# Routed token rows placed in per-expert regions of memory during attention, and loaded as contiguous runs

## The chip, the cores and the metric

The kernel runs on one core of one Trainium2 chip. The time is the device time of one execution in microseconds. The core has a matrix engine (TensorE, PE in the rows, with its weight loads as PEld), a vector engine (VectorE, DVE), a scalar engine (ScalarE, ACT), GpSimd (POOL) and SyncE (SP), which here does nothing but issue transfers. The engines run their own instruction streams and meet only through semaphores. Transfers issued by SP go through one hardware queue (q1 in the profile), indirect transfers issued by POOL through a software queue (q0); both are carried out by the core's 16 DMA engines.

## The reference

One transformer layer on 4 sequences of 512 tokens with 512 features, in float32. Attention has 16 heads of 32 features, with rotary positions, a layer norm on queries and keys, and the fourth power of the scores in place of the exponential. The feed-forward part is a mixture of 16 experts, of which each token uses 4, and one shared expert:

```
x = x + attention(layernorm(x))                  # a = tril((q k^T)^4); a / sum(a) @ v; @ w_out
h = layernorm(x)                                 # 2048 rows of 512
scores = sigmoid(h @ gate_weight.T)              # 16 experts in 4 groups
sel    = top 4 experts inside the top 2 groups   # groups ranked by the sum of their 2 best biased scores
w      = scores[sel] / sum(scores[sel]) * 2.5
y      = sum over sel of  w * (silu(h @ gate_e.T) * (h @ up_e.T)) @ down_e.T      # 512 -> 256 -> 512
out    = x + y + the shared expert's result
```

## The kernel before

The work goes in three stages. **Attention** handles the four sequences one after the other, each in 16 iterations `i` (4 head groups times 4 key blocks). In an iteration PE makes scores, ACT squares them, DVE and ACT square them again into `s_p4`, POOL multiplies the diagonal block by the causal mask (line 851, four instructions per iteration), and PE multiplies by `v` and by ones (line 552). PE's product of iteration `i` waits for POOL's masks of `i`, and the scores of `i + 2` come behind that product in PE's order. In between lie the routing of the sequence before (DVE: `group_sums` at i = 1 to `choice_places` at i = 8, then `place_rows` at i = 9 to 12, lines 1102 and 1103, which builds one-hot matrices, and PE's `table` at i = 15, line 498), and the splitting of the experts' weights into two float16 halves. The normalised rows are stored as float16 pairs of 2048 bytes to `xn_scratch`, with the 16 routing weights of the token behind them.

**Shared tiles**: 16 tiles of 128 tokens go through the shared expert, and beside them the routing of the last sequence is done piece by piece (function `routing(t)`, one piece behind each tile). A tile is: PE transposes the rows (line 597), ACT copies them to `xgT`, PE makes gate and up (line 606, 12 matmuls), ACT and DVE make the hidden values with a scale per row, PE transposes them (line 616) and makes down (line 627), and DVE scales the result into `yy` (line 1358, for routed tiles line 1367). Tiles are software pipelined: PE in step `t` does gate and up of `t`, the hidden transposes of `t - 1`, the row transposes of `t + 1` and down of `t - 1`.

**Routed tiles**: 80 tiles (64 full ones' worth of rows, plus up to one partly filled tile for each expert). `find_tiles` and `find_rows` turn the table into a list `row_id` of 80 x 128 token rows and an `expert_id` for each tile. For each tile POOL gathers the 128 rows by an indirect transfer (`gather`, line 879), picks each row's weight for the tile's expert (`weight`, line 866), and later adds the 128 rows of `yy` to `out` by an indirect transfer that accumulates (`scatter`, line 885). A scatter-add may not overlap another one, so POOL waits on the semaphore `added` for the last one before it issues the next; the row numbers for it are first copied to `sidx` (line 875). `yy` has two buffers, so DVE's write of tile `t` (line 1367) waits for the scatter-add of tile `t - 2`. SP loads each tile's down weights (`wd`, line 394, 512 KB) when the down product two tiles earlier is done (`y_ps`). Gate and up weights of all 17 experts lie in SBUF (`arena`).

A tile's order number is a `Tile` object: `t.at(d)` is its number plus d, `t.par` its parity, `TB` = 16 is the first routed tile and `NT` = 96 the end.

## Time and profile before

| | before |
|---|---|
| median of 3 runs | 1276.25 us (1272.9 to 1276.81) |
| the profiled execution | 1273.38 us, span 1271.6 us |
| mean granted TensorE clock | 0.895 of full speed |
| busy share of the span | PE 79%, DVE 63%, ACT 41%, POOL 34% |
| attention, about 0 to 690 us; shared tiles, 690 to 788 us; routed tiles, 788 us to the end | |

The profile is one execution; its span is from the first to the last instruction, and the device time holds 1.8 us more. The busy shares are averages over three stages with different limits, so each stage is read by itself, from its own stretch. In a row of the timeline an instruction stands with its start, its length, its engine and line, what it writes and reads, and in brackets how long the engine was idle before it and who released it. "issue" there is idle time that no wait explains.

### The profile page before, as it was taken

How to read it: one execution, taken by the hardware profiler on the slowest of the kernel's cores; microseconds unless marked ns; L12 is line 12 of the kernel's file. 1: busy time of each engine (PE TensorE's matmuls, PEld its weight loads, DVE VectorE, ACT ScalarE, POOL GpSimd, SP SyncE). 2: the span in 40 equal slices, each digit the busy share in tenths (PEclk: the TensorE clock that was granted, in tenths of full speed). 3: DMA queues.
4: the chain of work that ended last, by engine and by line, in shares of the span. 5: the costliest groups of instructions: out<-in, count | busy, mean ns of one | idle time of the engine just before them, and what ended most of it. 6: DMA issues, size and time to landing. Idle time of an engine off the chain costs nothing. (4 is left out here: it accounts for less than half of the span.)

```text
span 1271.6 us, 21652 instructions
## 1 busy us (share of the span) xinstructions
PE 1004.2 (79%) x5786; PEld 474.0 (37%) x5787; DVE 803.1 (63%) x1709; ACT 516.5 (41%) x950; POOL 434.3 (34%) x670
## 2 busy tenths in 40 slices
PE   5956798576997559876777889888888878888883
PEld 2421245122443214451225445444444434434441
DVE  2867678688695895768874866455455445545542
ACT  2366424745146552246543333333333333333331
POOL 0035300445002441004530001455555555555552
PEclk9967899778997789877887889999999999989997
DMA  8014530234501337302435788778888778877884
GB/s 325 1 49 168 166 148 1 77 124 150 185 0 46 122 131 265 134 1 99 149 120 185 241 303 281 183 184 186 190 182 194 178 182 181 193 167 179 192 178 82
DMA packets 76791, 194.43 MB, mean 153 GB/s; under 512 B 9920, under 2 KB 11072, under 8 KB 75328
## 3 DMA queue, kind: packets, MB, share of 16 engines
q1 hardware_dynamic: 58816, 150.58, 34.2%
q0 software_dynamic: 17920, 43.26, 19.4%
q8 instruction: 17, 0.28, 0.1%
q14 instruction: 38, 0.31, 0.1%
HBM read 132.72 MB, written 61.10 MB: 152 GB/s over the span
## 5 line engine op out<-in xcount | busy, mean ns | idle before, releaser
L851 POOL TENSOR_TENSOR s_p<-s_p,c_causal 128x128 f32<-128x128 f32 x256 | 171.9, 698 | 483.9 <-DVE s_p L1188 479.9
L606 PE MATMUL bank<-arena,xgT 128*128 (+1 forms) x1152 | 284.8, 384 | 4.0 <-ACT xgT L815 3.1
L552 PE MATMUL bank<-s_p,vtok 128*32 128x128 f32 (+3 forms) x512 | 118.9, 590 | 102.1 <-DVE arena L1138 56.7
L462 PE MATMUL bank<-arena 128*128 128x512 f32 x384 | 172.9, 609 | 5.6 <-DVE arena L1158 3.6
L808 ACT ACTIVATE hT<-bank 128x512 f16<-128x512 f16 x96 | 57.3, 597 | 274.1 <-PE bank L616 274.1
L606 PEld LDWEIGHTS bank<-arena,xgT 128*128 128x128 f16 x1152 | 108.5, 99 | 131.0 <-issue 41.2
L627 PE MATMUL bank<-wd,hT 128*128 128x512 f16 x576 | 147.0, 393 | 0.7 <-ACT hT L808 0.7
L885 POOL DMA_INDIRECT out<-yy,sidx x80 | 128.6, 1607 | 46.0 <-issue 41.6
L1367 DVE TENSOR_SCALAR yy<-bank,hsc 128x512 f32<-128x512 f32 x80 | 60.0, 750 | 130.5 <-DMA out<-yy,sidx 122.5
L768 ACT ACTIVATE arena<-bank 128x512 f32<-128x512 f32 (+3 forms) x256 | 98.0, 436 | 100.8 <-PE bank L538 73.8
L815 ACT ACTIVATE xgT<-bank 128x1024 f16<-128x1024 f16 x96 | 98.2, 1023 | 82.1 <-PE bank L597 80.8
L597 PE MATMUL bank<-ident,xg 128*128 128x128 f16 x768 | 61.3, 225 | 66.0 <-DMA xg<-xn_scratch,gidx 66.0
L462 PEld LDWEIGHTS bank<-arena 128*128 128x128 f32 x384 | 73.9, 195 | 96.6 <-issue 96.5
L1188 DVE TENSOR_TENSOR s_p<-arena 128x512 f32<-128x512 f32 (+3 forms) x128 | 63.6, 524 | 63.5 <-ACT arena L768 59.9
L879 POOL DMA_INDIRECT xg<-xn_scratch,gidx x80 | 85.9, 1074 | 41.0 <-issue 40.2
L1327 DVE TENSOR_TENSOR hh<-sg,bank 128x256 f32<-128x256 f32 x96 | 40.3, 420 | 74.8 <-ACT sg L824 74.1
L552 PEld LDWEIGHTS bank<-s_p,vtok 128*32 128x32 f32 x512 | 26.5, 120 | 161.9 <-POOL s_p L851 95.0
L597 PEld LDWEIGHTS bank<-ident,xg 128*128 128x128 f16 x768 | 47.4, 100 | 105.6 <-DMA xg<-xn_scratch,gidx 98.6
L552 PE MATMUL bank<-s_p,ones 128*32 128x128 f32 (+3 forms) x512 | 81.4, 565 | 0.0
L1131 DVE SCALAR_TENSOR_TENSOR arena<-arena 128x768 f16<-128x768 f32 x68 | 77.0, 1133 | 0.0
L538 PE MATMUL bank<-arena 32*128 32x512 f16 (+3 forms) x768 | 57.8, 350 | 22.6 <-ACT arena L768 11.6
L627 PEld LDWEIGHTS bank<-wd,hT 128*128 128x128 f16 x576 | 54.0, 101 | 50.5 <-issue 6.6
(154 smaller groups left out, 1358.9 us busy)
## 6 DMA issues: line engine op xcount, KB each, us to landing
wd<-w_scratch SPq DMA_DIRECT2D x82, 512.0 KB, 4.2
arena<-w_experts SPq DMA_DIRECT2D x34, 768.0 KB, 5.9
w_scratch<-arena SPq DMA_DIRECT2D x34, 768.0 KB, 4.5
arena<-w_scratch SPq DMA_DIRECT2D x17, 1024.0 KB, 8.1
xin<-x SPq DMA_DIRECT2D x5, 1024.0 KB, 9.4
arena<-x SPq DMA_DIRECT2D x4, 1024.0 KB, 6.6
x_scratch<-arena SPq DMA_DIRECT2D x4, 1024.0 KB, 4.4
xn_scratch<-vtok SPq DMA_DIRECT2D x4, 1024.0 KB, 5.1
```

The costliest lines, as they stand in the source:

```text
L462: mm = pe.matmul(bank[w][:], xnT[:, c, m * P:m * P + P], wqkv[:, c, w * E:w * E + E], start=(c == 0), stop=(c == EC - 1))
L552: mm = pe.matmul(bank[6 + n][r, P * kb:N], w, s_p4[:, (i - 1) % 2, j, 0:N - P * kb], start=(kb == 0), stop=(kb == MB - 1), skip_group_chec ...
L597: mm = pe.transpose(oct16(bank[k])[:, c], xg[:, k, 0:E].bitcast(F16)[:, c * P:c * P + P], ident16[:])
L606: mm = pe.matmul(bank[2 + k][:], xgT[:, k, xh * EC + c, :], w, start=(c == 0 and xh + wh == 0), stop=(c == EC - 1 and xh == 1))
L627: mm = pe.matmul(bank[5 + k][:], hT[:, k, hh_ * FC + c, :], wd[:, k, wh, c, :], start=(c == 0 and hh_ + wh == 0), stop=(c == FC - 1 and hh ...
L768: act.activation(s_sq[:, j, 0:N - P * kb], bank[j][:, 0:N - P * kb], ACT.Square, scale=1.0 / (QS * QS)).then_inc(sq_done, 1)
L815: act.activation(xgT[:, k], oct16(bank[k]), ACT.Copy).then_inc(gT_sb, 1)
L851: pool.tensor_tensor(d, d, C["causal"][:], ALU.mult).then_inc(p4_masked, 1)
L879: pool.indirect_dma_start(out=xg[:, k], out_offset=None, in_=xn_dram, in_offset=bass.IndirectOffsetOnAxis(ap=gidx[:, k:k + 1], axis=0)).th ...
L885: pool.indirect_dma_start(out=out, out_offset=bass.IndirectOffsetOnAxis(ap=sidx[:, k:k + 1], axis=0), in_=yy[:, k], in_offset=None, comput ...
L1131: dve.scalar_tensor_tensor(out=halves[:, j, 1, a], in0=stage[:, j, a], scalar=WS, in1=halves[:, j, 0, a], op0=ALU.mult, op1=ALU.subtract). ...
L1188: dve.tensor_tensor(s_p4[:, i % 2, j, 0:N - P * kb], s2, s2, ALU.mult).then_inc(p4_done[0], 1)
```

## The change

The list of rows by table lookup and the gathers are gone. The routing now computes, for each of a token's four choices, a place in a region of its expert: region `e` begins at row `e * CAPR` of a new array `xs_scratch` of 36864 rows of 2056 bytes (512 words of the row, the token's number, the weight of that choice). During the attention of the next sequence (iterations 9 to 12) POOL writes the rows of the sequence before to their places: one round per choice, each of four indirect transfers of 128 rows, `place_rows(k)`. Between two rounds it writes the next choice's weights into the same buffer `xrow`, which it may do only when the four transfers of the round before have landed (`scattered`). The last sequence's rounds run beside the shared tiles, and after them 16 indirect transfers of `spare` rows fill the tail of each region. Rows that no token fills point to spare rows of `out`.

A routed tile is then a run of 128 consecutive rows: `find_tiles` computes its first row `row_off`, and SP loads it by an ordinary transfer (`load_rows`) into one of four buffers `xg`. POOL only takes the token numbers out of the loaded rows (`row_numbers`) and issues the scatter-adds, which still go one at a time. SP's load of tile `t` in the loop waits for `numbers`, that is for POOL's `row_numbers` of tile `t - 2`, which stands right ahead of the scatter-add of tile `t - 4`. DVE reads the weight from the loaded row. `place_rows` and `add_table` on DVE and `table` and the table lookups on PE are gone. `find_tiles` stands after shared tile 4 and no longer after 9 and 10. Four experts' weights, not five, are loaded early.

```diff
 def row_weights(b, k):  (POOL, new)
+                if k == 0:
+                    pool.wait_ge(places_ready, b + 1)
+                else:
+                    pool.wait_ge(scattered, b * (ROUND * TOPK) + k * ROUND)
+                pool.tensor_tensor(xrow[:, :, E + 1], w4[:, :, k], ones[:, 0:MB], ALU.mult).then_inc(tails, 1)
+            def place_rows(k):
+                for m in range(MB):
+                    pool.indirect_dma_start(out=xs_dram, out_offset=bass.IndirectOffsetOnAxis(
+                        ap=place_id[:, m, k:k + 1], axis=0), in_=xrow[:, m].bitcast(I32), in_offset=None).then_inc(scattered, 16)
+            def sequence(b, before):
                 for i in range(NG * MB):
+                    k = i - 9
+                    if before is not None and 0 <= k < TOPK:
+                        row_weights(before, k)
                     for j in range(HG):
...
                         pool.tensor_tensor(d, d, C["causal"][:], ALU.mult).then_inc(p4_masked, 1)
+                    if before is not None and 0 <= k < TOPK:
+                        place_rows(k)
...
+            for k in range(TOPK):
+                row_weights(B - 1, k)
+                pool.wait_ge(tails, (B - 1) * TOPK + (k + 1))
+                place_rows(k)
+            pool.wait_ge(ids_ready, 1)
+            for e in range(NX):
+                pool.indirect_dma_start(out=xs_dram, out_offset=bass.IndirectOffsetOnAxis(ap=spare_idx[:, e:e + 1], axis=0),
+                                        in_=spare[:].bitcast(I32), in_offset=None).then_inc(scattered, 16)
+            def row_numbers(t):
+                q = t.quarter
+                pool.tensor_tensor(sidx[:, q:q + 1], xg[:, q, E:E + 1].bitcast(I32), zero[:], ALU.add).then_inc(numbers, 1)
...
             def step(t):
-                weight_and_rows(t)
-                pool.wait_ge(y_sb, t.at(-3))
-                pool.wait_ge(added, t.at(-4 - TB) * 16)
-                scatter_numbers(t.plus(-3))
-                scatter(t.plus(-4))
+                k, n = t.par, t.plus(-TB)
+                others = n.uses(-1 if k == 0 else 0) * 16
+                pool.wait_ge(numbers, n.at(1))
+                if not t.below(TB + 2):
+                    pool.wait_ge(added[k], n.uses(-1) * 16)
+                if not t.is_(TB):
+                    pool.wait_ge(added[1 - k], others)
+                if not t.is_(NT - 2) and not t.is_(NT - 1):
+                    pool.wait_ge(rows_in[t.plus(2).quarter], t.plus(2).rounds() * 16)
+                pool.wait_ge(y_sb, t.at(1))
+                row_numbers(t.plus(2))
+                scatter(t)
 def load_rows(t):  (SP)
+                at = sp.value_load(row_off[0:1, bass.ds(t.at(-TB), 1)], min_val=0, max_val=XROWS - P)
+                if t.below(TB + 4):
+                    sp.wait_ge(h_ready, t.at(-3))
+                else:
+                    sp.wait_ge(numbers, t.at(-1 - TB))
+                sp.dma_start(xg[:, q].bitcast(I32), xs_dram[bass.ds(at, P), :]).then_inc(rows_in[q], 16)
...
+            def routed_step(t):
+                if not t.is_(NT - 2) and not t.is_(NT - 1):
+                    load_rows(t.plus(2))
+                load_down(t)
             sp.wait_ge(ids_ready, 1)
-            load_down(Tile(None, TB))
+            sp.wait_ge(spare_out, 16 * NX)
+            sp.wait_ge(scattered, 16 * (B * MB * TOPK + NX))
+            load_rows(Tile(None, TB))
+            load_rows(Tile(None, TB + 1))
...
-            tile_pairs(sp, TB + 2, NT, load_down)
+            tile_fours(sp, TB + 4, NT - 4, routed_step)
 find_tiles (DVE), its new part
+                tensor_tensor per_tile = (end[e] <= tile)        # 128 x 1280
+                tensor_reduce past = sum over e of per_tile
+                tensor_tensor per_tile = per_tile * nt[e]        # 128 x 1280
+                tensor_reduce rows = sum over e of per_tile
+                rows = (tile - rows) * 128 + past * CAPR         # three small instructions
+                expert_id = min(past + 1, 16);  row_off = rows
```

In the last part of this listing, from `find_tiles` on, the statements are written short.

How the instructions stand is shown at three places. First POOL's stream in attention, from the last mask of iteration 8 to the first of iteration 10. Before:

```order
L849 REGISTER_ALU
L851 TENSOR_TENSOR s_p<-s_p,c_causal 128x128 [waits p4_done_even]
L851 TENSOR_TENSOR s_p<-s_p,c_causal 128x128 [waits p4_done_odd]
L849 REGISTER_ALU
L851 TENSOR_TENSOR s_p<-s_p,c_causal 128x128 [waits p4_done_even]
L851 TENSOR_TENSOR s_p<-s_p,c_causal 128x128 [waits p4_done_odd]
```

The same place in the changed kernel:

```order
L835 TENSOR_TENSOR xrow<-w,ones 128x4 [waits places_ready]
L850 REGISTER_ALU
L854 TENSOR_TENSOR s_p<-s_p,c_causal 128x128 [waits p4_done_even]
L854 TENSOR_TENSOR s_p<-s_p,c_causal 128x128 [waits p4_done_odd]
L850 REGISTER_ALU
L854 TENSOR_TENSOR s_p<-s_p,c_causal 128x128 [waits p4_done_even]
L852 ISA [waits p4_done_odd]
L854 TENSOR_TENSOR s_p<-s_p,c_causal 128x128 [waits tails]
L840 DMA xs_scratch<-xrow,place_id 36864x514 x4
L834 ISA
L835 TENSOR_TENSOR xrow<-w,ones 128x4 [waits scattered]
L850 REGISTER_ALU
```

Between the masks of two iterations now stand four indirect transfers and an instruction that waits for all four to have landed; the masks of the next iteration stand behind it.

Second POOL's stream in the loop of the routed tiles, one tile. Before:

```order
L864 REGISTER_ALU [waits gT_ps]
L865 ISA [waits h_ready]
L865 TENSOR_LOAD expert_id
L866 COPY wr<-xg 128x1
L872 COPY gidx<-row_id 128x1
L879 DMA xg<-xn_scratch,gidx 128x544
L903 REGISTER_ALU [waits y_sb]
L875 REGISTER_ALU [waits added]
L875 COPY sidx<-row_id 128x1
L885 DMA out<-yy,sidx 2176x512
```

In the changed kernel (`added_even` and `added_odd` are the scatter-adds of even and odd tiles):

```order
L886 ISA [waits numbers]
L890 ISA [waits added_odd,added_even]
L891 REGISTER_ALU [waits rows_in2]
L873 TENSOR_TENSOR sidx<-xg,zero 128x1 [waits y_sb]
L877 DMA out<-yy,sidx 2176x512
```

The weight and the gather are gone from between two scatter-adds; the wait for the last scatter-add, one small instruction and the next scatter-add stay in this order.

Third SP's stream in the same loop, one tile. Before:

```order
L393 ISA [waits y_ps]
L393 TENSOR_LOAD expert_id
L394 ISA
L394 DMA wd<-w_scratch 128x2x1024
L392 REGISTER_ALU
```

In the changed kernel:

```order
L337 TENSOR_LOAD row_off
L337 ISA x2
L342 ISA [waits numbers]
L342 DMA xg<-xs_scratch 128x514
L392 REGISTER_ALU
L392 TENSOR_LOAD expert_id
L394 REGISTER_ALU
L395 ISA [waits y_ps]
L395 DMA wd<-w_scratch 128x2x1024
```

The load of the rows, with its wait for POOL's `numbers`, now stands ahead of each load of down weights on SP.

## Rows read from the trace of the kernel before

**Rows 1.** Busy time by stretch; columns: us, each engine's, PEclk, DMA share, GB/s.

```profile
830.00:1260.00 430.00, 357.64 (x2167) 171.77 (x2165) 213.92 (x585) 144.51 (x217) 235.52 (x361) 0.98 0.78 179
```

**Rows 2.** Waits from 830 to 1255 us; columns: total us, times, longest us.

```profile
DVE yy L1367 <- DMA out<-yy,sidx: 115.5, 69, 2.0
...
POOL sidx L875 <- DMA out<-yy,sidx: 82.8, 71, 3.0
```

**Rows 3.** The scatter-adds, line 885; issue in ns, then issue to landing.

```profile
L885 POOL DMA_INDIRECT out<-yy,sidx x80: 1571/1605/1793, 802.5 to 1264.1; - x80
...
DMA to landing us min/median/max: 4.4/4.9/6.7
```

**Rows 4.** Timeline of POOL, one ordinary period of the routed tiles.

```profile
1006.26 1.60 POOL L885 DMA_INDIRECT out<-yy,sidx  x1 [0.54 <-issue]
...
1011.24 0.18 POOL L875 COPY sidx<-row_id 128x1 int32 x1 [1.03 <-DMA out<-yy,sidx]
1011.96 1.61 POOL L885 DMA_INDIRECT out<-yy,sidx  x1 [0.54 <-issue]
```

**Rows 5.** Timeline of POOL at the end, after the last gather.

```profile
1253.35 1.57 POOL L885 DMA_INDIRECT out<-yy,sidx  x1 [0.50 <-POOL sidx L875]
...
1258.69 1.59 POOL L885 DMA_INDIRECT out<-yy,sidx  x1 [0.49 <-POOL sidx L875]
```

**Rows 6.** Timeline of SP: two loads of down weights in different periods.

```profile
1010.03 0.55 SPq L394 DMA_DIRECT2D wd<-w_scratch  x1
...
1030.86 0.55 SPq L394 DMA_DIRECT2D wd<-w_scratch  x1
```

**Rows 7.** Timeline of POOL in the period of the second of them.

```profile
1029.86 1.60 POOL L885 DMA_INDIRECT out<-yy,sidx  x1 [0.54 <-issue]
...
1035.79 0.18 POOL L875 COPY sidx<-row_id 128x1 int32 x1 [2.06 <-DMA out<-yy,sidx]
1036.51 1.61 POOL L885 DMA_INDIRECT out<-yy,sidx  x1 [0.54 <-issue]
```

**Rows 8.** Timeline of POOL in the second sequence: masks of iterations 9, 12, 13 (and 14).

```profile
282.12 2.71 POOL L851 TENSOR_TENSOR s_p<-s_p,c_causal 128x128 f32<-128x128 f32 x4 [6.46 <-DVE s_p L1188]
...
295.35 2.95 POOL L851 TENSOR_TENSOR s_p<-s_p,c_causal 128x128 f32<-128x128 f32 x4 [1.87 <-DVE s_p L1188]
306.20 5.40 POOL L851 TENSOR_TENSOR s_p<-s_p,c_causal 128x128 f32<-128x128 f32 x8 [7.90 <-DVE s_p L1188]
```

**Rows 9.** DVE's groups from 281 to 300 us: the removed one-hot rows.

```profile
L1103 DVE TENSOR_SCALAR rb<-c_iota,kf,tok 128x256 f16<-128x256 f32 x12 | 5.6, 467 | 0.0
L1102 DVE TENSOR_SCALAR ra<-c_iota,kf 128x128 f16<-128x128 f32 x12 | 4.5, 375 | 0.0
```

**Rows 10.** The tile `xg`: gathers on POOL in ns, and all loads' landing.

```profile
L879 POOL DMA_INDIRECT xg<-xn_scratch,gidx x80: 972/1072/1293, 779.9 to 1237.2; - x80
...
DMA to landing us min/median/max: 2.7/3.8/6.6
```

**Rows 11.** Timeline of PE: gate and up of shared tiles 7 to 11.

```profile
734.78 2.11 PE L606 MATMUL bank<-arena,xgT 128*128 128x512 f16 x9
...
748.45 2.67 PE L606 MATMUL bank<-arena,xgT 128*128 128x512 f16 x9
753.56 2.10 PE L606 MATMUL bank<-arena,xgT 128*128 128x512 f16 x9
...
758.26 2.10 PE L606 MATMUL bank<-arena,xgT 128*128 128x512 f16 x9
...
765.48 2.10 PE L606 MATMUL bank<-arena,xgT 128*128 128x512 f16 x9
```

**Rows 12.** Timeline of DVE: a reduction over 1024 elements in the routing.

```profile
708.89 1.22 DVE L1000 TENSOR_REDUCE rank<-rb 128x64 f32<-128x1024 f32 x1
```

**Rows 13.** Timelines of SP and PE before the first routed tile.

```profile
786.16 0.43 SPq L380 DMA_DIRECT2D x1r<-x_scratch  x1
...
786.59 0.61 PE L597 MATMUL bank<-ident,xg 128*128 128x128 f16 x8
```

More of the change, by code:

```diff
@@ L50 @@
 NT = TB + RT
-WC = 32
-XW = E + WC
+XW = E + 2
+CAPR = T + P
+XROWS = NX * CAPR + NX * P
 XS, WS = 1024.0, 256.0
@@ L89, in shared, with tile_fours @@
         return self.lo < TB
-def tile_pairs(eng, lo, hi, step):
-    with eng.Fori(0, (hi - lo) // 2) as r:
-        step(Tile(r, lo))
-        step(Tile(r, lo + 1))
+def tile_fours(eng, lo, hi, step):
+    with eng.Fori(0, (hi - lo) // 4) as r:
+        for k in range(4):
+            step(Tile(r, lo + k))
 def constants():
@@ L361, in _ @@
                         load_expert(e)
-                if b:
-                    store_weights(b - 1)
+                if b == 0:
+                    sp.wait_ge(spare_ready, 1)
+                    for j in range(NX):
+                        at = NX * CAPR + j * P
+                        sp.dma_start(xs_dram[at:at + P, :], spare[:].bitcast(I32)).then_inc(spare_out, 16)
                 sp.wait_ge(x1_ready, MB * (b + 1))
@@ L398, in shared_step @@
             def shared_step(t):
-                if t.r is not None or t.lo < TB - 2:
+                if t.below(TB - 2):
                     load_rows(t.plus(2))
@@ L589, in gather_T @@
                 k = t.par
[L590 to L593 removed]
+                pe.wait_ge(rows_in[t.quarter], t.rounds() * 16)
                 if not t.below(2):
@@ L734, in sequence @@
                     act.wait_ge(qkv_ps, b * (3 * MB) + (3 * m + 3))
-                    if m == 0 and before is not None:
-                        act.wait_ge(xn2_out, b * 16)
                     act.activation(vtok[:, m, :], bank[2][:], ACT.Copy).then_inc(v_sb, 1)
@@ L785, in sequence @@
                 copy_first(b + 1, 3)
+                if before is not None:
+                    act.wait_ge(xn2_out, b * 16)
+                    act.wait_ge(scattered, b * (16 * MB * TOPK))
                 for m in range(MB):
@@ L883, in scatter @@
-            def scatter(t):
-                k = t.par
-                pool.indirect_dma_start(out=out, out_offset=bass.IndirectOffsetOnAxis(ap=sidx[:, k:k + 1], axis=0),
-                                        in_=yy[:, k], in_offset=None, compute_op=ALU.add).then_inc(added, 16)
-            def weight_and_rows(t):
-                weight(t.plus(-2))
-                pool.wait_ge(weights_here, t.at(-1 - TB))
-                pool.wait_ge(numbers, t.at(-1 - TB) * 2 if not t.below(TB + 4) else t.at(2 - TB))
-                if t.is_(NT - 1):
-                    gather_numbers(t.plus(-1), again=True)
-                else:
-                    gather_numbers(t.plus(1))
-                gather(t)
@@ L1266, in find_tiles @@
                 dve.drain()
-                hot = C["col_onehot"][:].rearrange("p (h e) -> p h e", h=CH)
-                for i, v in enumerate((base, nt)):
-                    o = oh4[:, i * CH * NX:(i + 1) * CH * NX].rearrange("p (h e) -> p h e", h=CH)
-                    dve.tensor_tensor(o, hot, v.unsqueeze(1).to_broadcast([P, CH, NX]), ALU.mult)
-                    dve.drain()
-                    dve.tensor_reduce(d2[:, i, :], o, AX_X, ALU.add)
+                dve.tensor_tensor(end, base, nt, ALU.add)
@@ L1294, in find_rows @@
                 dve.drain()
-                dve.tensor_copy(row_id[:], free[:]).then_inc(ids_ready, 1)
+                dve.tensor_scalar(rows, rows, float(P), None, ALU.mult)
+                dve.drain()
+                dve.scalar_tensor_tensor(out=rows, in0=past, scalar=float(CAPR), in1=rows, op0=ALU.mult, op1=ALU.add)
+                dve.drain()
+                dve.tensor_scalar(past, past, 1.0, float(NX), ALU.add, ALU.min)
+                dve.tensor_copy(row_off[:], rows)
+                dve.drain()
```

308 lines of the change are left out of this document (104 added, 204 removed).

## The prediction

> **What bounds the kernel now.** I read the table of stages first, then each stage's waits, then the timeline of one period of it. The routed tiles are the longest stage: 80 scatter-adds, the first issued at 802.5 and the last at 1264.1 us, so 79 intervals of 5.84 us on average [rows 3]. PE is not what sets this interval. A shared tile with the same work takes it 4.70 us, from one gate-and-up to the next [rows 11], and the TensorE clock is granted at 0.98 in this stretch [rows 1]. In the list of waits the reader sees DVE and POOL wait for the landing of scatter-adds, 69 and 71 times [rows 2]. The timeline shows why: a scatter-add is issued at 1006.26, POOL can copy the next row numbers at 1011.24, when it has landed, and issues the next one at 1011.96 [rows 4]. The period is 4.98 us of landing and 0.72 us from landing to issue, 5.70 in all. Gathers and weights lie inside those 5 us and cost nothing while they stay there. The few longer intervals make the mean of 5.84. At the end of the kernel, with no gather left, the interval is 5.34 [rows 5], so 5.34 is the floor for scatter-adds that go one at a time.
>
> In attention the masks on POOL wait for DVE, and PE for the masks. Iterations 9 to 12 take 13.23 us from the first mask of 9 to that of 12, and 10.85 more to 13 [rows 8]. All three sequences that carry routing show this spacing within 0.1 us.
>
> **The change, part by part.** The sum is made against the profiled execution, 1273.4 us, which is 2.9 us under the median of the runs.
>
> *Attention.* POOL issues four indirect transfers behind the masks of iterations 9 to 12, and ahead of the masks of 10, 11 and 12 it waits until the four before have landed. The masks are queued behind that wait, and PE's product and, two iterations on, the scores wait for the masks. Per iteration: masks 2.7 [rows 8]; three issues of 1.05, from the gather's 1.07 [rows 10], ahead of the last transfer; its landing; the weights' instruction and two gaps, about 0.5. A plain indirect write stands in no row. Its landing lies between the 3.8 of loads [rows 10] and the 4.9 of an accumulating write [rows 3]; I take 4.4, in the middle, because four of them follow each other. That makes 2.7 + 3.15 + 4.4 + 0.5 = 10.75 us, and 32.2 us for three iterations in place of 13.23: +19.0. Behind the masks of 12 only the issue of four stands, 4.2 us, so 13 follows after 2.8 + 4.2 + 0.2 = 7.2 in place of 10.85: -3.65. DVE's normalisation work of that iteration fits into it, as it need not wait any longer. The one-hot rows on DVE, 10.1 us in three iterations [rows 9], are gone, but POOL is now the later one, so this is not a gain of its own; the same holds for PE's table. The choice's weights add about as much on DVE as the integer steps take away. Per sequence +15, three sequences **+45**. With a landing of 3.8, and issues and gaps at their shortest, the cycle is 9.6 and the term +33; with 6.7, the slowest landing of a scatter-add [rows 3], less a quicker issue, 12.5 and about +63.
>
> *Shared tiles.* PE's wait for the table costs 13.67 - 4.70 = 9.0 and the lookups 7.22 - 4.70 = 2.5 [rows 11]; both go: -11.5. `find_tiles` now has four instructions over 1280 elements at 1.5, scaled from 1.22 for 1024 [rows 12], and some fifteen small ones at 0.27: 10 us in one piece between the hidden values of tiles 4 and 5, of which DVE's slack takes about 1.3; PE then runs slower for a few microseconds, as tile 8 did at 2.67 behind a wait where 2.10 is usual [rows 11]. +11. The term is **0**, between -6 and +6. POOL's last four rounds (each as in attention, some 9 us) and 16 spare transfers at 1.05 take 53 us from about 724 and end at about 781 with the last landing, just ahead of SP.
>
> *The boundary.* A gather fetched the rows of the first routed tile early. SP reaches that load only behind its last residual load, at 786.16 + 0.43 [rows 13]; it lands 3.8 later [rows 10], at 790.4, and PE wants the rows at 786.59 [rows 13]. PE stands 3.8 us, once; the first scatter-add comes without a gather ahead of it, which gives back about 1. **+3.5**, between 0 and +10.
>
> *Routed tiles.* The chain is unchanged: landing, one small instruction on POOL, issue. What moves is the traffic beside it. SP's load of rows waits for `row_numbers`, which stands right ahead of a scatter-add, and the load of down weights stands behind it in SP's queue, with `y_ps` long given. So both loads, 257 and 512 KB, now start when each scatter-add starts. Before, the weights were issued 3.77 us behind a scatter-add (1010.03 against 1006.26) and landed mostly after it [rows 4, 6]. In one period they came 1.00 us behind it (1030.86 against 1029.86), and that scatter-add took 5.93 us to land and 6.65 to the next [rows 6, 7], against 4.98 and 5.70. The changed order makes every period like that one: SP is released some 0.4 us ahead of the issue, the rows go out then and the weights about 0.9 behind. I take 6.65 for 75 intervals and 5.4 for the last four, which have no such loads: 498.8 + 21.6 = 520.4 in place of 461.6: **+58.8**. From below the period is 5.34 (-39 in all), if the loads don't touch it; from above 6.7 + 0.72 = 7.4 [rows 3, 4], the slowest landing seen, +115.
>
> The loads themselves are early enough: they start four and two tiles ahead, and PE's 4.70 fits into 6.65. The weight copies on POOL that go were hidden in POOL's wait for landing, so they give nothing.
>
> Sum: 1273.4 + 45 + 0 + 3.5 + 58.8 = **1381 us**; with the bounds of attention, boundary and a period between 6.3 and 6.9, its own range is 1340 to 1420.
>
> **Rivals.** *The loads pass beside the scatter-add* (0.20). The period then stays at 5.70, the interval of [rows 4], or falls to 5.34; 79 intervals make 450 or 422, so -11 to -40, and with attention and boundary 1273.4 + 48.5 - 25 = 1297, between 1282 and 1311. For it: most scatter-adds did land in about 5 us with some traffic near. Against it: the one period with the new order did not [rows 7].
> The Trainium skill (DMA: Bandwidth & Descriptors, section Queues, rings and completion order) has each DMA engine go round the queues that hold work and drain a whole packet, typically some 9 to 17 descriptors, before it switches. By that rule a scatter-add's few rows on an engine would go in one piece and wait for at most one piece of the other queue, so the result would be near this rival's 1297; the 0.95 us lost in [rows 7] speaks for a finer mixture.
>
> *Faster* (0.12). The transfers of a round land before POOL needs them, so attention costs only the issue that DVE's removed 10 us leave uncovered, about 5 us per sequence, +15; and the period falls to 5.34: 1273.4 + 15 + 3.5 - 39 = 1253. Its place is the wait ahead of the masks of iterations 10 to 12; it decides where attention costs less than 35 us in all with the period at the floor. Against it: landing plus three issues is at least 6.9 us, and iteration 10 came 4.4 us after 9.
>
> *Worse* (0.11). Two loads delay the scatter-add more than one did, to a period of 7.1, and writes of 2056 bytes in scattered places land as slowly as the slowest: 1273.4 + 63 + 8 + (75 x 7.1 + 21.6 - 461.6 = 92.5) = 1437. *No change* (0.03): gains and losses cancel, 1276.
>
> **How the numbers follow.** The forecast has 0.54 and is the likeliest. Less than 0.3% either way, 4 us, can't be told from no change here. The first rival lies above 1280 and counts as slower, so slower has 0.54 + 0.20 + 0.11 = 0.85, less 0.01 for its lower edge; same 0.04, faster 0.12. For 8 in 10 the range runs from 1290, which takes in most of the first rival, to 1425.
>
> **What would show it.** In attention, POOL's first masks of iterations 9 to 12 some 10.8 us apart, each with a wait for a transfer to `xs_scratch` ahead of it; a spacing under 6 us refutes that term. In the routed tiles, a landing of scatter-adds near 5.9 in the median and 6.65 between two issues, with SP's two loads within 1 us of each; 5.0 and 5.7 with the same order on SP refutes the second. In the shared tiles, one wait of PE for DVE of about 9 us behind tile 4 and none behind 7. At the boundary one wait of PE for a row load of about 4 us. The prediction is wrong altogether if PE, not the scatter-add, ends the waits of the routed tiles.

## The result and the profile after

| | before | changed |
|---|---|---|
| median of 10 runs | 1275.52 us (1269.22 to 1285.31) | 1392.39 us (1388.05 to 1398.35) |
| ratio, 95% interval | | 1.0919 (1.0886 to 1.0952) |
| the profiled execution, span | 1271.6 us | 1393.0 us |
| to the first gate-and-up of the shared tiles | 692.1 | 725.9 (+33.8; forecast +45) |
| from there to the first gate-and-up of the routed tiles | 96.3 | 126.6 (+30.3; forecast 0, and 3.5 for the boundary) |
| from there to the first scatter-add | 14.1 | 12.9 (-1.2) |
| first to last scatter-add, 79 intervals | 461.6 | 518.4 (+56.8; forecast +58.8) |
| behind the last scatter-add's issue | 7.5 | 9.2 (+1.7) |

The time lies 11 us over the forecast 1381, and the profiled execution, whose stages the table shows, 14. Attention cost a quarter less than its term, the routed tiles what was forecast, and the shared tiles, whose term was 0, cost 30 us with the boundary.

**Routed tiles.** The scatter-adds of the changed kernel, to hold against [rows 3]: in the first line number, duration of the issue (ns) and the first and last start, in the second the time from issue to landing.

```profile
L877 POOL DMA_INDIRECT out<-yy,sidx x80: 1557/1563/1819, 865.4 to 1383.8; - x80
...
DMA to landing us min/median/max: 4.6/5.6/7.0
```

(1383.8 - 865.4) / 79 is 6.56 us, where it was 5.84. The timeline of POOL and SP in one period, to hold against [rows 4, 6]:

```profile
1123.99 0.35 SPq L342 DMA_DIRECT2D xg<-xs_scratch  x1
...
1124.28 1.63 POOL L877 DMA_INDIRECT out<-yy,sidx  x1 [0.47 <-issue]
...
1125.27 0.56 SPq L395 DMA_DIRECT2D wd<-w_scratch  x1
...
1130.39 0.18 POOL L873 TENSOR_TENSOR sidx<-xg,zero 128x1 int32<-128x1 int32 x1 [4.47 <-DMA out<-yy,sidx]
1130.74 0.35 SPq L342 DMA_DIRECT2D xg<-xs_scratch  x1
1131.04 1.56 POOL L877 DMA_INDIRECT out<-yy,sidx  x1 [0.48 <-POOL sidx L873]
```

The rows go out 0.29 us ahead of the scatter-add and the down weights 0.99 behind it, as the prediction had it, and 6.11 us pass until POOL can go on, where 4.98 did. The waits of the whole kernel say the same, and show a second engine waiting, which turned out not to be the bound:

```profile
POOL sidx L873 <- DMA out<-yy,sidx: 321.9, 75, 5.4
...
PE bank L620 <- DMA wd<-w_scratch: 98.1, 53, 3.4
```

**Attention.** POOL in the second sequence, to hold against [rows 8]. The masks of iteration 9 start at 280.33, those of 10, 11, 12 and 13 at:

```profile
294.19 0.20 POOL L835 TENSOR_TENSOR xrow<-w,ones 128x4 f32<-128x4 f32 x1 [5.18 <-DMA xs_scratch<-xrow,place_id]
294.34 1.69 POOL L854 TENSOR_TENSOR s_p<-s_p,c_causal 128x128 f32<-128x128 f32 x4
296.18 1.00 POOL L840 DMA_INDIRECT xs_scratch<-xrow,place_id  x1 [0.15 <-issue]
297.48 0.97 POOL L840 DMA_INDIRECT xs_scratch<-xrow,place_id  x1 [0.30 <-issue]
...
302.94 0.20 POOL L835 TENSOR_TENSOR xrow<-w,ones 128x4 f32<-128x4 f32 x1 [1.95 <-DMA xs_scratch<-xrow,place_id]
303.10 1.68 POOL L854 TENSOR_TENSOR s_p<-s_p,c_causal 128x128 f32<-128x128 f32 x4
...
312.45 0.20 POOL L835 TENSOR_TENSOR xrow<-w,ones 128x4 f32<-128x4 f32 x1 [2.69 <-DMA xs_scratch<-xrow,place_id]
312.60 3.03 POOL L854 TENSOR_TENSOR s_p<-s_p,c_causal 128x128 f32<-128x128 f32 x4
...
320.62 4.14 POOL L854 TENSOR_TENSOR s_p<-s_p,c_causal 128x128 f32<-128x128 f32 x8
```

Three rounds take 32.3 us (280.33 to 312.60), where the forecast was 32.2, and 13 comes 8.0 behind 12 (forecast 7.2). They are not alike, though: 14.0, 8.8 and 9.5, not 10.75 each. The bracket of L835 shows the main reason: 5.18, 1.95 and 2.69 us of idle time for the landing. From the start of the last issue to L835 it is 6.15, 2.91 and 3.65 us.

**Shared tiles.** PE is busy for 83.2 of 96.3 us in this stage before and for 87.9 of 126.6 in the changed kernel, at a granted clock of 0.91 and 0.85 (means over parts at full and at half speed). Columns as in [rows 1], the kernel before first:

```profile
692.10:788.40 96.30, 83.21 (x528) 44.66 (x529) 69.63 (x220) 35.61 (x52) 3.02 (x6) 0.91 0.79 270
```

```profile
725.90:852.50 126.60, 87.88 (x488) 43.97 (x489) 68.38 (x189) 35.69 (x52) 32.24 (x36) 0.85 0.81 281
```

The long waits of PE in the changed kernel's stage, without one of 4.34 us for DVE at 748.94 that the kernel before has too (4.33 us at 713.97). In the bracket stands how long it was idle and who released it:

```profile
776.06 0.61 PE L609 MATMUL bank<-ident,h 128*128 128x128 f16 x4 [9.04 <-DVE h L1271]
807.88 1.03 PE L590 MATMUL bank<-ident,xg 128*128 128x128 f16 x8 [6.54 <-DMA xg<-xn_scratch]
820.76 1.04 PE L590 MATMUL bank<-ident,xg 128*128 128x128 f16 x8 [5.55 <-DMA xg<-xn_scratch]
829.03 0.40 PE L609 MATMUL bank<-ident,h 128*128 128x128 f16 x4 [3.11 <-DVE h L1271]
833.90 1.03 PE L590 MATMUL bank<-ident,xg 128*128 128x128 f16 x8 [3.83 <-DMA xg<-xn_scratch]
849.16 1.04 PE L590 MATMUL bank<-ident,xg 128*128 128x128 f16 x8 [4.42 <-DMA xg<-xs_scratch]
```

The first is `find_tiles`, the last the boundary; the forecast had 9 and 4 for them. The four in between, 19.0 us, were not in it. The second has its cause on SP: two stores of the last expert's halves (row "x2"), and nothing issued until both have landed, for 13.5 us.

```profile
788.20 1.70 SPq L321 DMA_DIRECT2D w_scratch<-arena  x2
803.43 0.33 SPq L335 DMA_DIRECT2D xg<-xn_scratch  x1
```

The others come while the DMA engines have no time left. Two stretches, columns as in [rows 1]; the last two are DMA share and GB/s:

```profile
775.00:800.00 25.00, 23.94 (x149) 12.60 (x150) 14.61 (x42) 10.03 (x15) 10.01 (x13) 0.92 0.94 352
800.00:830.00 30.00, 14.79 (x70) 6.73 (x67) 5.42 (x16) 4.55 (x7) 16.23 (x17) 0.83 1.01 311
```

From 801 to 850 us, the transfers by kind; the last column is the median time from issue to landing:

```profile
arena<-w_scratch SPq DMA_DIRECT2D x4, 1024.0 KB, 19.9
...
x1r<-x_scratch SPq DMA_DIRECT2D x7, 256.0 KB, 7.0
xg<-xn_scratch SPq DMA_DIRECT2D x4, 256.0 KB, 19.6
...
xs_scratch<-spare,spare_idx POOLq DMA_INDIRECT x16, 9.7
```

A load of 256 KB of rows takes 19.6 us there in the median. POOL's 16 spare transfers go out in this stretch, 800.9 to 820.1, behind its last rounds.

### The profile page after: what moved, and what is told of

Its sections match the earlier page's. It is cut to its first block and busy times, and to the rows that moved or that the text cites. A ratio compares the mean times of both kernels' runs of the same rounds, so it can differ in the third digit from the quotient of the medians.

```text
span 1393.0 us, 20557 instructions
## 1 busy us (share of the span) xinstructions
PE 1007.2 (72%) x5650; PEld 480.1 (34%) x5651; DVE 767.8 (55%) x1570; ACT 517.3 (37%) x950; POOL 389.6 (28%) x524
## 5 line engine op out<-in xcount | busy, mean ns | idle before, releaser
L599 PE MATMUL bank<-arena,xgT 128*128 (+1 forms) x1152 | 290.4, 390 | 3.2 <-ACT xgT L798 3.1
L854 POOL TENSOR_TENSOR s_p<-s_p,c_causal 128x128 f32<-128x128 f32 x256 | 161.4, 657 | 417.1 <-DVE s_p L1126 413.0
L550 PE MATMUL bank<-s_p,vtok 128*32 128x128 f32 (+3 forms) x512 | 126.1, 618 | 138.1 <-POOL s_p L854 99.6
L469 PE MATMUL bank<-arena 128*128 128x512 f32 x384 | 169.0, 598 | 1.7 <-issue 1.7
L873 POOL TENSOR_TENSOR sidx<-xg,zero 128x1 int32<-128x1 int32 x82 | 15.0, 184 | 382.1 <-DMA out<-yy,sidx 321.9
L798 ACT ACTIVATE xgT<-bank 128x1024 f16<-128x1024 f16 x96 | 98.3, 1024 | 30.3 <-PE bank L590 26.2
L550 PEld LDWEIGHTS bank<-s_p,vtok 128*32 128x32 f32 x512 | 29.6, 125 | 203.3 <-POOL s_p L854 135.8
L550 PE MATMUL bank<-s_p,ones 128*32 128x128 f32 (+3 forms) x512 | 87.9, 579 | 0.0
L536 PE MATMUL bank<-arena 32*128 32x512 f16 (+3 forms) x768 | 61.5, 370 | 21.9 <-DVE arena L1082 11.0
L840 POOL DMA_INDIRECT xs_scratch<-xrow,place_id x64 | 64.4, 1006 | 17.6 <-issue 16.5
```

Of the source, the lines that this page charges most:

```text
L469: mm = pe.matmul(bank[w][:], xnT[:, c, m * P:m * P + P], wqkv[:, c, w * E:w * E + E], start=(c == 0), stop=(c == EC - 1))
L550: mm = pe.matmul(bank[6 + n][r, P * kb:N], w, s_p4[:, (i - 1) % 2, j, 0:N - P * kb], start=(kb == 0), stop=(kb == MB - 1), skip_group_chec ...
L599: mm = pe.matmul(bank[2 + k][:], xgT[:, k, xh * EC + c, :], w, start=(c == 0 and xh + wh == 0), stop=(c == EC - 1 and xh == 1))
L798: act.activation(xgT[:, k], oct16(bank[k]), ACT.Copy).then_inc(gT_sb, 1)
L840: pool.indirect_dma_start(out=xs_dram, out_offset=bass.IndirectOffsetOnAxis(ap=place_id[:, m, k:k + 1], axis=0), in_=xrow[:, m].bitcast(I3 ...
L854: pool.tensor_tensor(d, d, C["causal"][:], ALU.mult).then_inc(p4_masked, 1)
```

## The experiments

Medians of different groups of runs are compared by their ratio to the kernel before, which ran beside each group: 1274.79 us in the first group of four, 1274.19 in the second, 1262.0 in the third and 1271.7 beside the last run.

**Attention: the wait alone.** (`beat` is a tile of its own for the added instruction.)

```diff
-                    if before is not None and 0 <= k < TOPK:
-                        row_weights(before, k)
                     for j in range(HG):
...
-                        if before is not None and 0 <= k < TOPK and j == HG - 1:
-                            pool.wait_ge(tails, before * TOPK + (k + 1))
...
                     if before is not None and 0 <= k < TOPK:
+                        row_weights(before, k)
+                        pool.wait_ge(tails, before * TOPK + (k + 1))
+                        pool.tensor_tensor(beat[:, k:k + 1], zero[:], zero[:], ALU.add)
                         place_rows(k)
```

> Attention, the wait alone: POOL's wait for the four transfers of the round before, and the weights' instruction, stand behind the masks of iterations 10 to 12 and no longer ahead of them; one instruction of 128x1 is added. Theory (masks queue behind issue plus landing): in the changed kernel the three rounds take 14.0 + 8.8 + 9.5 = 32.3 us from the first masks of 9 to those of 12, with POOL idle 5.2, 2.0 and 2.7 for the landing. Behind the masks (1.7 us) most of that is covered: 5.2 leaves 3.5, the other two about 0.5 each, so about 5.5 us less per sequence, three sequences 16 us: about 1377, between 1368 and 1384. Rival (issue time alone makes the cost, the landing does not): no change, 1392 +- 4.

Measured: 1390.65 us, ratio 1.0912 (1.0841 to 1.0983), no change. The theory's number missed and the rival's came. Yet POOL still stands 3.87 and 4.14 us for the landing, so it is not the issues alone. The timeline shows that the covered part came back as a longer landing:

```profile
286.83 0.96 POOL L841 DMA_INDIRECT xs_scratch<-xrow,place_id  x1 [0.30 <-issue]
287.81 1.69 POOL L851 TENSOR_TENSOR s_p<-s_p,c_causal 128x128 f32<-128x128 f32 x4
293.37 0.20 POOL L836 TENSOR_TENSOR xrow<-w,ones 128x4 f32<-128x4 f32 x1 [3.87 <-DMA xs_scratch<-xrow,place_id]
...
298.43 0.96 POOL L841 DMA_INDIRECT xs_scratch<-xrow,place_id  x1 [0.30 <-issue]
299.42 1.68 POOL L851 TENSOR_TENSOR s_p<-s_p,c_causal 128x128 f32<-128x128 f32 x4
305.24 0.20 POOL L836 TENSOR_TENSOR xrow<-w,ones 128x4 f32<-128x4 f32 x1 [4.14 <-DMA xs_scratch<-xrow,place_id]
...
309.85 1.11 POOL L841 DMA_INDIRECT xs_scratch<-xrow,place_id  x1 [0.30 <-issue]
310.99 1.68 POOL L851 TENSOR_TENSOR s_p<-s_p,c_causal 128x128 f32<-128x128 f32 x4
312.79 0.20 POOL L836 TENSOR_TENSOR xrow<-w,ones 128x4 f32<-128x4 f32 x1
```

From the last issue to POOL's next step: 6.54 and 6.81 us in two rounds, and at most 2.94 in the third, where the masks cover it all. In the first two SP stores a half of an expert's weights and loads the next (768 KB each, at 283.61 and 296.05); in the third it issues nothing until 319.47. In the changed kernel the 5.18 of idle time is likewise the round with such a store and load, at 284.38; a pair just ahead of a round, at 302.02, goes with the 2.69, and the 1.95 has none. So the landing goes with what SP moves beside it. That was seen in two kernels, not tested by moving those stores.

**Attention: issue and wait.**

```diff
...
-                    if before is not None and 0 <= k < TOPK:
-                        place_rows(k)
+                    if before is not None and k >= 0:
+                        halves = [k] if i < NG * MB - 1 else [k, k + 1]
+                        for h in halves:
+                            if h % 2 == 0:
+                                row_weights(before, h // 2)
...
+                            place_rows(h // 2, range(h % 2 * 2, h % 2 * 2 + 2))
```

> Attention, issue and wait: two transfers per iteration from 9 to 15 and four behind 15, each behind the masks, a round's wait too. Theory: an iteration then costs POOL 2.7 of masks and 2.55 of issues where 4.4 was usual, so 0.9 us longer for seven iterations at most, and no landing is waited for. The 33.8 us by which attention is later in the changed kernel fall to between 0 and 15: about 1365, between 1357 and 1375. Rival (the writes themselves slow the other engines' memory traffic, or the weights and places on DVE cost it): attention stays 25 us or more later, 1384 or more.

Measured: 1355.44 us, ratio 1.0618 (1.0542 to 1.0694), 37 us less than the changed kernel. The first gate-and-up of the shared tiles comes at 689.3, 36.6 earlier than at 725.9 and even 2.8 ahead of the kernel before. It takes all of the attention term away with the same writes in place, so what cost there was four issues and a landing in one piece ahead of the next masks, and not the traffic or the new work of DVE.

**Routed tiles: the loads behind the issue.** `issued` is a new semaphore, `mark` a tile for the instruction that raises it.

```diff
-                    sp.wait_ge(numbers, t.at(-1 - TB))
+                    sp.wait_ge(issued, t.at(-3 - TB))
...
                 scatter(t)
+                pool.tensor_tensor(mark[:, t.quarter:t.quarter + 1], zero[:], zero[:], ALU.add).then_inc(issued, 1)
```

> Routed tiles: a small instruction behind each scatter-add on POOL releases SP's load of rows, and with it the load of down weights behind it, so both go out about 2 us behind the scatter-add's issue instead of 0.3 ahead and 1 behind. Nothing else is moved. Theory (the loads' descriptors mix with the scatter-add's and lengthen its landing): interval of scatter-adds falls from 6.56 us to about 5.5, 75 x 1.06 = 80 us less: about 1315, between 1300 and 1340. Rival (PE's wait for down weights sets the period, as the list of waits of the changed kernel suggests with 98 us): the weights come 1 to 2 us later still, so the interval stays at 6.56 or grows, 1392 or more.

Measured: 1332.83 us, ratio 1.0462 (1.0388 to 1.0536), 60 us less than the changed kernel. The scatter-adds:

```profile
L878 POOL DMA_INDIRECT out<-yy,sidx x80: 1556/1562/1622, 862.5 to 1320.1; - x80
...
DMA to landing us min/median/max: 4.4/4.8/6.3
```

The median landing falls from 5.6 to 4.8 and the interval from 6.56 to 5.79, not to the expected 5.5. Both loads still move in every period and are later than they were, so neither their bytes as such nor PE's wait for weights made the 6.56; where they lay did. Below 5.79 something else stands: POOL now waits for DVE's result, 50 times.

```profile
POOL sidx L874 <- DVE yy L1293: 162.9, 50, 3.8
...
POOL sidx L874 <- DMA out<-yy,sidx: 98.2, 29, 4.8
```

**Routed tiles: the price of the two loads.**

```diff
-                sp.dma_start(xg[:, q].bitcast(I32), xs_dram[bass.ds(at, P), :]).then_inc(rows_in[q], 16)
+                if t.below(TB + 4):
+                    sp.dma_start(xg[:, q].bitcast(I32), xs_dram[bass.ds(at, P), :]).then_inc(rows_in[q], 16)
+                else:
+                    sp.dma_start(xg[:, q, E:E + 2].bitcast(I32), xs_dram[bass.ds(at, P), E:E + 2]).then_inc(rows_in[q], 16)
```

> Routed tiles, price of the two loads: from the fifth routed tile on SP loads only number and weight of each row (8 bytes instead of 2056; the features of earlier rows stay in the buffer, so this leaves out loading the routed rows), at the same moment. Theory (descriptors of either load mix with the scatter-add's): the weights, 512 KB, remain, so the interval falls from 6.56 by about a third of the 0.86 us above the period of 5.70 before, to between 6.1 and 6.4. Rival (the rows' load alone does it): 5.7 or less. Rival (neither load does it): 6.56.

Measured once: 1378.67 us. The scatter-adds:

```profile
L880 POOL DMA_INDIRECT out<-yy,sidx x80: 1557/1563/1817, 858.7 to 1367.7; - x80
...
DMA to landing us min/median/max: 4.4/5.5/6.8
```

The interval is 6.44, just outside what was expected: without the features of the rows, a third of the bytes, it falls by 0.12 us in this one run. The number of pieces of the rows' load stayed (128, one per row), so the run alone does not tell those pieces from the down weights.

The single transfers in the trace of the changed kernel do. A scatter-add's first piece starts 2.1 us behind its issue (median). By then the rows' load, issued ahead of it, is through: over the 80 scatter-adds hardly any of its pieces starts between the first and the last piece of the scatter-add. Of the 256 pieces of the down weights 119 do on average (8 in the kernel before, 3 with the loads behind the issue, 107 in this run). There the two transfers alternate piece by piece: from 1128 to 1129 us 63 pieces of the scatter-add start, of 176 ns each, and 63 of the weights, of 98 ns. A scatter-add has 8 pieces for each of the 16 engines; 8 x 98 ns is 0.78 us (an estimate), near the 0.8 by which the landing is longer. The period of [rows 7] has 157 such pieces of weights, that of [rows 4] none. So by these records the down weights make the loss, and the rows' load next to nothing of it.

**Routed tiles: weights first.** SP issues `load_down(t)` ahead of `load_rows(t + 2)`, and `load_down` waits for `issued`:

```diff
-                if not t.below(2):
+                if not t.below(TB + 2):
+                    sp.wait_ge(issued, t.at(-1 - TB))
+                elif not t.below(2):
                     sp.wait_ge(y_ps, t.at(-1))
```

> Routed tiles: as in the run with loads behind the issue, and SP issues the down weights ahead of the rows. There the interval fell to 5.79 only, and POOL waited 50 times for the result of DVE: from one scatter-add's issue to the weights' load 3.8 us, 4.2 to landing, 1.7 down product, 2.6 to DVE's result and 0.8 to the issue two tiles later, 11.5 for two. With the weights 1.5 us earlier this loop is 10 us for two, and the landing (4.8 + 0.72) sets the interval again: 5.45, 27 us less than there, 1306, between 1298 and 1315. Rival (the loads' order changes nothing, the scatter-adds themselves take 5.8 beside these loads): 1330.

Measured: 1327.9 us, ratio 1.0422 (1.0383 to 1.0462), interval (1318.1 - 862.3) / 79 = 5.77. The expected number missed by far, and the rival's came. The landing was 4.8 in the median, and 4.8 + 0.72 is 5.52, so the landing did not set it. The rows had become late in their turn, as the waits show (PE, 73 times; with the rows ahead of the weights it waited for them twice, 5.5 us in all):

```profile
PE bank L595 <- DMA xg<-xs_scratch: 69.0, 73, 3.9
```

**Routed tiles: rows one tile further ahead.**

```diff
                 load_down(t)
...
+                if not t.is_(TB) and not any(t.is_(n) for n in range(NT - 3, NT)):
+                    load_rows(t.plus(3))
```

> Routed tiles: weights first, as in the last run of this kind, and SP's rows one tile further ahead (tile t + 3 behind the weights of t, released when the tile four before has used its rows). There the interval stayed at 5.77 and PE waited 73 times for rows: from the scatter-add that releases them to the one that adds them 22.6 us, four intervals of 5.65. Theory (the scatter-add's own landing, 4.8 in the median, plus 0.72 is what is left when neither load is late and neither lies beside it): 5.45 to 5.55, so 78 x 0.25 = 20 us less than 1328: 1308, between 1298 and 1316. Rival (two loads in a period of 5.5 always reach one scatter-add or the other): 5.7 or more, 1324 or more.

Measured: 1311.48 us beside 1262.0, ratio 1.0387 (1.0342 to 1.0432). The interval is (1296.3 - 854.1) / 79 = 5.60, with a landing of 4.6, so between the two expectations; the ratio's interval overlaps that of weights first. POOL still waits 18 times for DVE's result there. What holds the mean above the 5.34 of [rows 5] was not tried further; 5.34 itself is no floor, as the shortest interval here is 5.21.

**Shared tiles: the halves early.**

```diff
-            for n in range(NH - 2, NH):
-                store_half(n)
+                if t == 6:
+                    for n in range(NH - 2, NH):
+                        store_half(n)
```

> Shared tiles: SP stores the last expert's two halves at tile 6 and not behind tile 9; where it waits for them stays. Theory (SP's stall of 13.5 us for this store, from 790 to 803, was hidden by PE's stall in the kernel before and is bare now): PE's wait of 6.5 us for rows ahead of 807.9 goes, 1385, between 1380 and 1389. Rival (the DMA engines are full, and their bytes set the stage's length): the wait moves elsewhere, 1392 +- 4.

Measured: 1384.37 us, ratio 1.0844 (1.0766 to 1.0922), 8 us less than the changed kernel by the medians, at intervals that overlap. In its profile PE's wait of 6.54 is gone and the stage takes 120.1 us in place of 126.6. So SP's stall makes this wait. The stall stands in the kernel before too, from 741.66 to 753.92 us, over PE's long step of [rows 11] (734.78 to 748.45):

```profile
741.66 1.31 SPq L325 DMA_DIRECT2D w_scratch<-arena  x2
753.92 0.34 SPq L344 DMA_DIRECT2D xg<-xn_scratch  x1
```

That the removal of the table laid it bare is read from these places, not tested by itself.

**Shared tiles: the spare rows doubled.**

```diff
+            for e in range(NX):
+                pool.indirect_dma_start(out=xs_dram, out_offset=bass.IndirectOffsetOnAxis(ap=more_idx[:, e:e + 1], axis=0),
+                                        in_=spare[:].bitcast(I32), in_offset=None).then_inc(scattered, 16)
             for e in range(NX):
```

> Shared tiles: 16 more indirect writes of 128 spare rows (4.2 MB, to rows that hold spare rows already) ahead of the 16 there are. Theory (the DMA engines' bytes set the length of this stage: 0.81 busy share and 281 GB/s there, 0.79 and 270 before): 4.2 MB take 10 to 15 us, 1403 to 1408. Rival (what costs is where SP and POOL stand, not bytes): POOL has 40 us without work there, so 1392 to 1396.

Measured: 1399.82 us, ratio 1.0975 (1.0935 to 1.1016): 7 us more by the medians, at intervals that overlap, and 11 in the stage of the profile (137.6 against 126.6). That is between the two expectations, and of the 11 three are a longer wait for the first routed rows (7.42 against 4.42). It speaks for the bytes without settling their price.

**Shared tiles: `find_tiles` in seven pieces**, behind tiles 4 to 10 (a generator with six `yield`s, one `next` per tile).

> Shared tiles: find_tiles on DVE in seven pieces, one behind each of tiles 4 to 10, none longer than 1.6 us but the first; nothing else. Theory (PE's wait of 9.04 us for DVE behind tile 4 is part of the sum): it goes, and 6 to 9 us with it, 1385, between 1381 and 1388. Rival (SP's loads and the bytes set the end of the stage, so PE waits later instead): 1392 +- 4.

Measured: 1378.81 us beside 1262.0, ratio 1.0888 (1.0847 to 1.0928), against 1.0919: 4 us, less than the 6 expected at least, at intervals that overlap. PE's wait of 9.04 is gone, and none for `h` from 750 to 788 us is over 1.01; the stage takes 122.4, 4.2 less. About half of the removed wait came back as waits for rows, one of them earlier and as long as before (6.23 us, at 795.18).

**All together.** First the three with weights first:

> All together: two transfers per iteration, halves stored at tile 6, down weights ahead of rows and both behind the scatter-add's issue. Sum of single effects on the changed kernel: -37 (1355 measured against 1392), -8, and -87 for the loads if the weights-first order gives 5.45: 1392 - 132 = 1260, between 1250 and 1275, which is under the kernel before (1275). If the weights-first order gives nothing beyond loads behind the issue: 1287.

Measured: 1282.35 us, ratio 1.0070 (1.0043 to 1.0096), outside 1250 to 1275 and near the 1287 expected for a weights-first order that gives nothing. Then with rows one tile further and `find_tiles` in pieces:

> All together: two transfers per iteration, halves at tile 6, find_tiles in pieces, weights first and rows one tile further. From 1282 with the loads at 5.74: 78 x 0.25 = 20 less if the interval falls to 5.5, and 6 less for the pieces: 1256, between 1248 and 1270, under the kernel before (1274). If neither works: 1282.

Measured: 1268.76 us beside 1262.0, ratio 1.0035 (1.0013 to 1.0058). The expected gain under the kernel before did not come; its interval is 5.61, and its stage of shared tiles 115.3 us, still 19 longer than before. At the end of that stage PE stands 9.81 us for the first routed rows, so these were loaded one shared tile earlier:

```diff
+                if t == TB - 1:
...
+                    sp.wait_ge(scattered, 16 * (B * MB * TOPK + NX))
+                    load_rows(Tile(None, TB))
+                    load_rows(Tile(None, TB + 1))
```

> The boundary, on top of all together: SP loads the rows of the first two routed tiles one shared tile earlier, ahead of the store and the residual load of its last step. In the kernel with all together PE stands 9.81 us for them (SP issues them at 796.5, the writes to regions have been issued by 783.5). Theory (SP's queue order makes this wait, as the prediction's boundary term had it): rows are issued at about 788, 6 to 8 us earlier, ratio to the kernel before from 1.0035 to about 0.998 (0.995 to 1.001). Rival (the last writes land late themselves, after 793): no change, 1.0035.

Measured: 1272.46 us beside 1271.7, ratio 1.0013 (0.9993 to 1.0033). The wait stayed, and the rows of this kernel show which of the two it is. SP's load and PE's wait for it, and then the 16 spare transfers:

```profile
795.11 1.85 SPq L341 DMA_DIRECT2D xg<-xs_scratch  x2
...
797.93 1.03 PE L597 MATMUL bank<-ident,xg 128*128 128x128 f16 x8 [11.23 <-DMA xg<-xs_scratch]
```

```profile
L876 POOL DMA_INDIRECT xs_scratch<-spare,spare_idx x16: 957/963/963, 765.3 to 784.3; - x16
...
DMA to landing us min/median/max: 7.7/9.0/9.8
```

The last spare write is issued at 784.3 and may land up to 9.8 us later, 794.1; only then may SP load, and it waits 9.5 us for this landing. So the writes' landing ends the shared stage there, not SP's order. No version was measurably faster than the kernel before; the last can't be told from it.

## Why the prediction was right, and where it was not

*Routed tiles, right.* The term of +58.8 measured +56.8, with the mean interval at 6.56 against a period of 6.65. The mechanism holds by experiment: with both loads issued behind the scatter-add the landing falls to 4.8 and 60 us come back. Of the two loads it is the down weights that lie beside the scatter-add; the rows, which the prediction counted with them, are through before its first piece. The size had been taken from a single period of the kernel before [rows 7], and that it stands for the mean of all is in part luck: the landing of 5.93 was high (5.6 in the median), and the longest tenth of the intervals, 7.4 us and more, lifts the mean again. The Trainium skill (DMA: Bandwidth & Descriptors, section Queues, rings and completion order) has an engine drain a packet of some 9 to 17 descriptors from one queue before it goes to another; the 1297 that the prediction drew from it was 95 us too low. The loss alone does not decide against that rule, as a wait for 9 to 17 pieces of weights of 98 ns would be 0.9 to 1.7 us (an estimate from that page's number and this trace's duration). The single transfers do: 63 pieces of the scatter-add and 63 of the weights in the same 1 us, one by one. Here the measurement decides.

*Attention, right in mechanism, by luck so near in the sum of the rounds, and wrong in one term of the whole.* Three rounds took 32.3 us where 32.2 were forecast, but masks of 2.7 and a landing of 4.4 for each stand for masks of 2.85, 1.69 and 1.68, and landings of 6.15, 2.91 and 3.65; three issues took 4.7 and twice 3.9, not 3.15. The errors cancel. Each sequence's +15 measured +14.3 in two of three (the third sequence's masks begin 181.6 us behind the second's, where it was 167.3; the shared tiles begin 134.9 behind the fourth's, where it was 120.6). From the third sequence to the fourth it was 6.0 only. The missed step is "three sequences +45": it did not count that the kernel before loses some 7 us at that place (POOL is idle 87.6 us between two sequences' masks there, 80.3 one sequence earlier, 81.0 at both places after the change), and the change removes the loss. The timeline gives as the cause that ACT waited for the store of the rows before it could write `vtok`, which held both (read from the rows, not tested by itself). A row of before and one of after, of ACT at the same place:

```profile
516.86 0.60 ACT L737 ACTIVATE vtok<-bank 128x512 f32<-128x512 f32 x1 [11.17 <-DMA xn_scratch<-vtok]
```

```profile
537.77 0.60 ACT L717 ACTIVATE vtok<-bank 128x512 f32<-128x512 f32 x1 [5.95 <-PE bank L469]
```

The rows have a buffer `xrow` of their own now. That buffer stood in the diff, and the wait in the profile. Also, the round's landing is not one number: it was about 3 us without SP's halves and 6.2 to 6.8 beside them.

*Shared tiles, wrong.* The step that failed is "the term is 0, between -6 and +6". Its parts were right where they were written down: the wait for DVE behind tile 4 was 9.04 (forecast about 9), and the table's and the lookups' waits went. What stood in their place was not 0 but +30.3 us with the boundary, some 26 without it. Three things were not written down. SP's stall for the last halves, 13.5 us, cost 6.5 (shown: it goes with the stores at tile 6); before, the removed wait for the table seems to have covered it. POOL's last rounds and spare rows were counted as POOL's time only, "end at about 781" (three rounds took 11.3 to 12.8 us in place of 9, and the last issue ended at 821, which includes attention's delay of 34); their 8.4 MB share the DMA engines with the expert loads, so that rows and residuals land late (DMA share 1.01, a row load 19.6 us). And PE, idle more often, ran at a lower granted clock: 0.85 over this stage where it was 0.91, and 87.9 us busy in place of 83.2, though with fewer matmuls (488 records against 528). Of the 30.3 us, 4.7 are busy time, 25.6 are idle time. The bytes are shown only in part: doubling the spare rows gave 7 to 11 us, and the last kernel's stage waits for their landing. What the last rounds alone cost was not tried. Of the DMA engines' ceiling, the Trainium skill (DMA: Bandwidth & Descriptors, section Specifications) gives 435 GB/s for the paths between a core's 16 and SBUF; the rows here show 1.01 busy at 311 GB/s, so this mixture of 2 KB rows and loads filled them well under that figure.

*The boundary* was forecast at +3.5 with a wait of 4; PE's wait was 4.42. In the changed kernel SP issues this load at 846.16, behind its last residual load at 844.47, as forecast. SP's order is not the only thing that can set it: in the last kernel the landing of the spare writes does.

*The total* came out within 11 us by luck in part: attention's 11 too many stand against 27 too few in the shared tiles. The rival in which the loads pass beside the scatter-add, and the one in which attention hides the landing, are both refuted: the first by the run with the loads behind the issue, the second by POOL's idle times ahead of the masks. The worse rival's period of 7.1 was not reached either.

## What to carry to other kernels

Where a queue's transfers decide a serial chain, ask not only whether a load is early enough but what it travels beside: moving two loads by 2 to 3 us, later, gave 60 us here, and by the single transfers only one of the two had lain beside the scatter-add. A term that removes a wait is complete only when the waits of every other queue during that wait have been looked up, SP's above all, since they may have been free under it. And writes that "end in time" on the issuing engine must still be counted in bytes against the stage they fall into.

## What the runs showed of the hardware

Four indirect writes of 128 rows of 2056 bytes are issued some 1.3 us apart and the last lands about 3 us behind its issue when SP issues nothing beside it, 6.2 to 6.8 beside a store and a load of 768 KB, and up to 13.5 for the spare rows in the full stretch of the shared tiles. A scatter-add of 128 rows and a load on SP's queue share the engines piece by piece, 176 ns and 98 ns in turn, and with 119 of the load's 256 pieces in between it landed in 5.6 us in place of 4.8. Cutting the load of rows from 2056 to 8 bytes per row, with as many rows, shortened the interval by 0.12 us only.
